# Group-norm statistics of the last stage moved from VectorE to two accumulating ScalarE passes, with all engine orders laid out anew

## What was changed

`channel_statistics` and `group_spread` leave VectorE. ScalarE takes the sum of each channel over the image (`group_sums`) and, with the group's mean from a matmul as bias, the sum of squared deviations (`group_squares`), each as one pass per channel tile with an accumulated output; the elementwise output goes to a tile that nobody reads. Division by the pixel count moves into the scales of two small ScalarE steps. The semaphores are cut accordingly, and `BANKS` says who must be done before a matmul may overwrite the shared convolution banks. The order of calls on every engine and of `RING` is new.

```diff
+            def group_sums(i):
+                act.wait_ge(out_read, 2 * (gate_n(i, 1) + 1))
+                for k in range(MT):
+                    after(act, group_passes, MT * PASSES.index(f"s{i}") + k)
+                    act.activation(unread[:, :], x[:, k, i, :], ACT.Identity, accum_out=sums[:, i, k:k + 1]).then_inc(group_passes, 1)
+            def group_squares(i):
+                act.wait_ge(group_mean_ready, i + 1)
+                after(act, offset_ready, MT * i)
+                act.activation(group_neg[:, :], group_ps, ACT.Copy, scale=-1 / PX).then_inc(group_centred, 1)
+                act.wait_ge(group_centred, i + 1)
+                for k in range(MT):
+                    act.wait_ge(group_passes, MT * PASSES.index(f"q{i}") + k)
+                    act.activation(unread[:, :], x[:, k, i, :], ACT.Square, bias=group_neg[:, k:k + 1],
+                                   accum_out=squares_sum[:, i, k:k + 1]).then_inc(group_passes, 1)
             def group_rstds(i):
...
-                act.activation(spread[:, :], group_ps, ACT.Ln, bias=t.gn_eps[0:MP, :]).then_inc(group_log, 1)
+                act.activation(group_ln[:, :], group_ps, ACT.Ln, bias=t.gn_eps[0:MP, :], scale=1 / PX).then_inc(group_log, 1)
...
             def group_means(i):
-                pe.wait_ge(channel_done, MT * (i + 1))
+                pe.wait_ge(group_passes, MT * (PASSES.index(f"s{i}") + 1))
...
-                pe.matmul(group_ps, t.group_avg, channel[:, i % 2, :, 0], start=True, stop=True).then_inc(group_mean_ready, 1)
+                pe.matmul(group_ps, t.group_avg, sums[:, i, :], start=True, stop=True).then_inc(group_mean_ready, 1)
...
-            def channel_statistics(j, half):
...
-                    dve.bn_stats(stats[:, k, half, :], x[:, k, j, cols(half)]).then_inc(stats_done, 1)
...
-            def group_spread(i):
...
```

The new order of ScalarE has 14 table loads in this stage in place of 10. Part of TensorE's new order:

```diff
             project_gate(2, 0)
             z(3, 0, 0, 1, 2)
+            z(3, 1, 0)
+            project_local(1, 0, 0, 1)
+            project_local(1, TEN, 0, 1)
             project_gate(2, 1)
-            z(3, 1, 0, 1, 2)
-            project_local(1, 0, 0, 1)
-            project_local(1, TEN, 0)
-            project_gate(3, 0)
-            project_local(1, TEN, 1)
-            project_local(1, 1, 0)
-            project_gate(3, 1)
-            project_local(1, 1, 1)
-            group_means(2)
-            group_variances(2)
-            group_means(3)
-            project_local(2, 0, 0)
-            group_variances(3)
...
             convolve(1, 0)
             convolve(1, 1)
+            project_gate(3, 0)
+            z(3, 1, 1, 2)
+            group_means(2)
+            project_local(1, 1, 0, 1)
+            mean(8)
+            group_variances(2)
+            project_gate(3, 1)
...
```

More of the change, by code:

```diff
@@ L1008, in gate_mix_and_project @@
         kernels = sb("kernels", [P, 2, P])
-        stats, channel = sb("stats", [MP, MT, 2, 6]), sb("channel", [MP, 2, MT, 2])
-        group_neg, spread, group_rstd, offset, shift = (
-            sb(what, [MP, MT]) for what in ("group_neg", "spread", "group_rstd", "offset", "shift"))
+        unread, sums, squares_sum = sb("unread", [MP, PX]), sb("sums", [MP, NB, MT]), sb("squares_sum", [MP, NB, MT])
+        group_neg, group_ln, group_rstd, offset, shift = (
+            sb(what, [MP, MT]) for what in ("group_neg", "group_ln", "group_rstd", "offset", "shift"))
         mean_ps, var_ps = psum("mean_ps", [P, NX]), psum("var_ps", [P, NX])
@@ L1031, in gate_mix_and_project @@
         conv_ready, conv_read, turned_ready = sem("conv_ready"), sem("conv_read"), [sem(f"turned_ready{c}") for c in VEC]
-        ema_steps = [sem("ema_w_steps"), sem("ema_h_steps")]
+        ema_steps = [[sem(f"ema_{axis}_steps{i}") for i in range(LAST)] for axis in "wh"]
         mixed_rows, mixed_columns = sem("mixed_rows"), [sem(f"mixed_columns{k}") for k in range(CT)]
@@ L1108, in sum_squares, with spread_weights, blank_borders @@
                 pool.tensor_tensor(sum_square[:, :], sum_square[:, :], square[:, 2, :], ALU.add).then_inc(sum_square_done, 1)
+            def spread_weights():
+                for k in range(len(TAPS)):
+                    pool.tensor_scalar(diag[:, k, :], t.ident, t.conv_w1[:, TEN, k:k + 1], 1.0, ALU.mult, ALU.mult).then_inc(diags, 1)
+            def blank_borders():
+                for c in range(CT):
+                    pool.memset(pad[c][:, :, :], 0.0).then_inc(borders, 1)
             sum_tiles(2)
-            for k in range(len(TAPS)):
-                pool.tensor_scalar(diag[:, k, :], t.ident, t.conv_w1[:, TEN, k:k + 1], 1.0, ALU.mult, ALU.mult).then_inc(diags, 1)
             sum_tiles(3)
+            spread_weights()
             sum_squares(2)
             sum_tiles(4)
+            blank_borders()
+            sum_squares(3)
             sum_tiles(5)
-            for c in range(CT):
-                pool.memset(pad[c][:, :, :], 0.0).then_inc(borders, 1)
-            sum_squares(3)
             sum_tiles(6)
+            sum_tiles(7)
             sum_squares(4)
-            sum_tiles(7)
             sum_squares(5)
@@ L1125, in _ @@
             sum_squares(7)
[L1126 to L1130, removed]
+            sum_tiles(8)
+            sum_tiles(9)
+            sum_squares(8)
+            sum_tiles(10)
+            sum_tiles(11)
+            sum_squares(9)
+            sum_squares(10)
+            sum_squares(11)
+            sum_tiles(12)
+            sum_tiles(13)
+            sum_squares(12)
+            sum_squares(13)
         @block.scalar
@@ L1239, in exchange, with copy_by_pixel @@
                                ).then_inc(turned_ready[c], 1)
-            def copy_by_pixel(i, c, *axes):
+            def copy_by_pixel(i, c, axis, *banks):
                 act.wait_ge(gated, CT * FINAL)
                 after(act, along_h, ON_PE.index((i, c)))
[L1244 to L1249, removed]
+                for bank in banks:
+                    item = pixel_at(i, c, axis, bank)
+                    act.wait_ge(ring_ready, item + 1)
+                    act.activation(by_pixel[:, axis, 4 * bank:4 * bank + 4, :].rearrange("p q c -> p (q c)"), ring[:, item % 2, :],
+                                   ACT.Copy).then_inc(ring_read, 1)
             def copy_along_w(i, c):
@@ L1263, in _ @@
             reciprocal_std(1)
+            load_tables(SILU)
+            silu_z(0, 0, 1, 2)
             scale_output_weights()
+            squares(3)
+            silu_z(0, 1, 0, 1)
+            load_tables(EXP_AND_LN)
             reciprocal_std(2)
             load_tables(SILU)
-            silu_z(0, 1, 0, 1, 2)
+            silu_z(0, 1, 2)
             normalise_for_z(1)
-            squares(3)
-            silu_z(1, 0, 0, 1, 2)
-            squares(4)
             load_tables(EXP_AND_LN)
@@ L1274, in _ @@
             load_tables(SILU)
+            silu_z(1, 0, 0, 1)
+            group_sums(0)
+            silu_z(1, 0, 2)
             silu_z(1, 1, 0)
+            group_squares(0)
+            squares(4)
+            normalise_for_z(2)
+            load_tables(EXP_AND_LN)
+            group_rstds(0)
+            normalise_for_local(0)
             squares(5)
+            load_tables(SILU)
             silu_z(1, 1, 1, 2)
-            normalise_for_z(2)
             load_tables(EXP_AND_LN)
@@ L1282, in _ @@
             reciprocal_std(5)
[L1283 to L1287, removed]
-            reciprocal_std(6)
[L1289 to L1294, removed]
+            pad_half(0, 0, 0)
+            pad_half(0, 0, 1)
+            first_tap(0, 0)
+            squares(7)
+            pad_half(0, TEN, 0)
+            group_sums(1)
+            pad_half(0, TEN, 1)
+            pad_half(0, 1, 0)
+            reciprocal_std(6)
             pad_half(0, 1, 1)
             first_tap(0, 1)
-            load_tables(SILU)
-            silu_z(2, 0, 1)
-            normalise_for_local(1)
             exchange(0, 0)
             finish_conv(0, 0)
+            finish_conv(0, 1)
             exchange(0, 1)
-            finish_conv(0, 1)
+            load_tables(SILU)
+            silu_z(2, 0, 0, 1)
+            group_squares(1)
             silu_z(2, 0, 2)
-            silu_z(2, 1, 0, 1, 2)
+            silu_z(2, 1, 0)
+            load_tables(EXP_AND_LN)
+            group_rstds(1)
+            normalise_for_local(1)
             normalise_for_z(3)
+            reciprocal_std(7)
+            load_tables(SILU)
+            silu_z(2, 1, 1, 2)
             silu_z(3, 0, 0, 1, 2)
[L1308 to L1311, removed]
+            silu_z(3, 1, 0)
+            pad_half(1, 0, 0)
+            pad_half(1, 0, 1)
+            first_tap(1, 0)
+            pad_half(1, TEN, 0)
+            pad_half(1, TEN, 1)
+            group_sums(2)
+            finish_conv(1, 0)
+            exchange(1, 0)
+            finish_conv(1, 1)
+            silu_z(3, 1, 1, 2)
+            group_squares(2)
             pad_half(1, 1, 0)
-            exchange(1, 0)
             pad_half(1, 1, 1)
```

(229 more changed lines are left out.)

184 lines of the change are left out of this document (56 added, 128 removed), and 4 rows, old and new, of the table BANKS.

## What the kernel has to compute

```python
# end of layer 0 (inner width 384)
y = y1 + y2 + y3 + y4
mu = jnp.mean(y, axis=-1, keepdims=True)
var = jnp.mean(jnp.square(y - mu), axis=-1, keepdims=True)
y = (y - mu) * jax.lax.rsqrt(var + 1e-05) * gamma + beta
y = y.reshape(B, H, W, D_INNER) * jax.nn.silu(z)          # z = gn(x) @ W_in[:, D_INNER:]
x = x + y @ W_out

# layer 1
def _gn(v, G=32, eps=1e-5):
    g = v.reshape(B_, H_, W_, G, C_ // G)
    m = jnp.mean(g, axis=(1, 2, 4), keepdims=True)
    s = jnp.var(g, axis=(1, 2, 4), keepdims=True)
    return ((g - m) / jnp.sqrt(s + eps)).reshape(v.shape)

proj = jnp.einsum('bhwd,dc->bhwc', _gn(x), W_in) + b_in   # 192 -> 384
local = depthwise_3x3(proj, conv_w)
lr, rl = ema_scan along w, both ways;  tb, bt = ema_scan along h, both ways
mixed = 0.25 * (lr + rl + tb + bt) + local
normed = (mixed - mu) * jax.lax.rsqrt(var + LN_EPS) * ln_g + ln_b
x = x + jnp.einsum('bhwc,cd->bhwd', normed, W_out) + b_out
```

## The kernel as it stood

| | before |
|---|---|
| median of three runs | 648.77 us |
| profiled execution | 648.35 us, span 646.5 us |
| TensorE (PE) busy | 537.4 us, 83% |
| VectorE (DVE) busy | 537.1 us, 83% |
| ScalarE (ACT) busy | 317.4 us, 49% |
| GpSimd (POOL) busy | 159.6 us, 25% |
| chain that ended last, by engine | PE 41%, DVE 10%, ACT 2%, issue 2%, POOL 1% |

### Its profile

How to read it: one execution, slowest core, us unless ns; L and a number is a source line. 1 busy time by engine, 2 the same in 40 slices (tenths; PEclk the granted TensorE clock), 3 DMA queues, 4 the chain that set the end, 5 groups by cost and what they waited for, 6 DMA issues and landing times.

```text
span 646.5 us, 5045 instructions
## 1 busy us (share of the span) xinstructions
PE 537.4 (83%) x1464; PEld 268.7 (42%) x1464; DVE 537.1 (83%) x564; ACT 317.4 (49%) x472; POOL 159.6 (25%) x126
## 2 busy tenths in 40 slices
PE   7899999466589961758997999996989889686896
PEld 6344444232257730324333444443434454344542
DVE  2999999588877679965796799999999999989463
ACT  3346534269857436646566765335226530644240
POOL 5000000202767502253751200000062205210410
PEclk8899999756655575768997999996989799699899
DMA  9200000000000000053000000000000010000102
GB/s 245 57 1 0 1 1 0 0 0 2 1 1 0 2 3 1 0 123 73 1 0 1 0 0 2 0 1 0 1 1 0 1 49 1 0 1 1 49 12 86
DMA packets 3749, 11.52 MB, mean 18 GB/s; under 512 B 412, under 2 KB 808, under 8 KB 3720
## 3 DMA queue, kind: packets, MB, share of 16 engines
q1 hardware_dynamic: 2960, 9.87, 5.7%
q10 hardware_dynamic: 760, 1.30, 0.8%
HBM read 8.02 MB, written 3.15 MB: 17 GB/s over the span
## 4 chain that ended last, share of the span: by engine, by line
PE 41%; DVE 10%; ACT 2%; issue 2%; POOL 1%; DVEq 0%; ACTq 0%
PE t_out_ps L1414 11%; PE t_conv_ps L1470 7%; PE t_ring L1405 7%; PE t_ring L1455 6%; DVE y L1704 4%; DVE t_ema_h L1710 2%; PE t_var_ps L1396 2%; PE t_conv_ps L1377 2%; PE t_conv_ps L1512 1%; PE t_mean_ps L1383 1%; PE t_out_ps L1392 1%; PE t_conv_ps L1435 1%; PE t_ring L1392 1%; DVE y L1770 1%; DVE t_ema_w L1710 1%
## 5 line engine op out<-in xcount | busy, mean ns | idle before, releaser
L1704 DVE SCALAR_TENSOR_TENSOR y<-t_pad,inner_params,y 128x1024 f32<-128x1024 f32 x64 | 91.8, 1437 | 1.8
L265 DVE SCALAR_TENSOR_TENSOR u<-c_pad,inner_params,u 128x1024 f32<-128x1024 f32 x64 | 82.2, 1284 | 2.2
L1414 PE MATMUL t_out_ps<-y,inner_params 128*96 128x512 f32 x180 | 82.2, 607 | 1.5 <-DVE u L1781 1.5
L1470 PE MATMUL t_conv_ps<-t_pad,t_diag 128*128 128x512 f32 x144 | 63.3, 597 | 0.0
L1098 POOL TENSOR_TENSOR t_sum_y<-y 128x512 f32<-128x512 f32 x12 | 22.9, 1911 | 161.0 <-DVE y L1764 148.5
L196 PE MATMUL c_conv<-c_ten_pad,c_diag 128*128 128x512 f32 x128 | 57.6, 608 | 0.0
L1405 PE MATMUL t_ring<-xz,model_params 96*128 96x512 f32 x96 | 47.0, 633 | 11.9 <-PEq L407 11.2
L1455 PE MATMUL t_ring<-t_xn,model_params 96*128 96x512 f32 x96 | 52.4, 692 | 4.8 <-ACT t_xn L1187 2.7
L1414 PEld LDWEIGHTS t_out_ps<-y,inner_params 128*96 128x96 f32 x180 | 30.0, 168 | 49.4 <-issue 48.9
L550 POOL TENSOR_TENSOR ssm_drive<-ssm_drive,ssm_dtu 128x528 f32<-128x528 f32 (+1 forms) x15 | 38.4, 2561 | 24.7 <-DVE ssm_drive L905 24.7
L721 PE MATMUL ssm_ps_b<-ssm_xd,ssm_half_ident 44*128 44x176 f32 (+2 forms) x36 | 19.4, 638 | 29.6 <-ACT ssm_xd L576 17.2
(11 more groups left out here) (192 smaller groups left out, 1023.5 us busy)
## 6 DMA issues: line engine op xcount, KB each, us to landing
u<-in_x SPq DMA_DIRECT2D x4, 768.0 KB, 10.1
xn<-in_x SPq DMA_DIRECT2D x3, 768.0 KB, 15.4
out<-u SPq DMA_DIRECT2D x3, 768.0 KB, 4.3
inner_params<-in_inner_params SPq DMA_DIRECT2D x1, 769.0 KB, 8.6
out<-u SPq DMA_DIRECT2D x2, 384.0 KB, 3.0
model_params<-in_model_params ACTq DMA_DIRECT2D x2, 288.0 KB, 8.4
xn<-in_x ACTq DMA_DIRECT2D x1, 384.0 KB, 5.4
xn<-in_x SPq DMA_DIRECT2D x1, 384.0 KB, 4.8
```

Source lines behind the costliest of these rows:

```text
L265: dve.scalar_tensor_tensor(out, window, t.conv_w0[:, c, k:k + 1], out, ALU.mult, ALU.add).then_inc(taps_done[c], 1)
L1414: last = pe.matmul(place[:, m, :], w[:, k, m * MP:(m + 1) * MP], part(b, half, k), start=(k == 0), stop=(k == CT - 1))
L1470: last = pe.matmul(conv_ps[:, half, :, :], diag[:, k, :], pad[TEN][:, half * ROWS + di:(half + 1) * ROWS + di, dj:dj + WW], start=(k == 0) ...
L1704: dve.scalar_tensor_tensor(here, window, t.conv_w1[:, c, k:k + 1], here, ALU.mult, ALU.add).then_inc(taps_done[c], 1)
```

## Timing with the edit

New time over old: 0.9706, so faster.

The changed kernel takes 629.13 us (median of four runs, 628.22 to 629.69) beside 648.37 us for the kernel before on the same chip: a ratio of 0.9706, 95% interval 0.9679 to 0.9734, or 19.2 us less. The forecast was 639 us.

What follows compares the result with a forecast made beforehand. VectorE and TensorE were taken to share the limit where the change acts. From 648.8 us, 7 us of late statistics and 3 us for the order came off, 10 us less: 639 us, range 629 to 648.

Steps and rivals of the forecast that it cites:

- Which engines are the limit: From 400 to 550 us VectorE and TensorE share the limit; neither gains alone for long.
- Half of the saving is early and does not come back: Images 0 and 1, statistics at 320 to 360 us: about half of VectorE's 14.2 us, little comes back by itself.
- The late half comes back whole, plus 3 us for the order: Where VectorE is full, 7 us come back whole; the new order fills part of TensorE's 11.7 idle us, 3 us.
- ScalarE has room: ScalarE, busy for half of the span, has room for 25 us: sixteen passes of 19.7 us, table loads of 5.1 us.
- the way to slower: Passes in series before all four images' local projection: 19.7 us added, 14.2 saved, about 655 us; chance of slower 0.09.
- TensorE's busy time was taken as fixed: From 400 to 550 us, a freed VectorE helps only until TensorE's 138.3 of 150 us are the bound.

## Afterwards

### Why the forecast had the direction right and the size wrong

The main cause of the 19.2 us is that the two parts of the change need each other: VectorE loses 16.5 us of work, and the new order is what lets the kernel use it. The forecast added the two parts up as if each stood by itself, and took 10 us. Measured apart:

| time in us | statistics on VectorE | none | on ScalarE |
|---|---|---|---|
| old order | 648.4 (647.3 beside the other kernels) | 644.65 | 669.96 |
| new order | 642.44 | 631.11 | 629.13 |

With the order alone the kernel gains 4.9 us; with the statistics merely left out of the old order it gains 2.6 us. Together that would be 7.5 us. The whole change gains 19.2. That 629.1 us still lies in the forecast's range of 629 to 648 us, at its very end, speaks for the width of the range and not for the sum.

**Which engines are the limit: held for VectorE, as far as it was tried.** The forecast said that VectorE and TensorE share the limit and that neither gains alone for long. In the old order, with every statistic left out, the kernel took 644.65 us, 2.6 us less. In its profiled execution (649.8 us, the longest of six) VectorE was busy 11.2 us less between 360 and 600 us (216.2 for 227.4 us) and its idle time grew by as much. The forecast still let 7 us come back from VectorE alone; 2.6 us did, with all 16.5 us of the work gone.

**Half of the saving is early and does not come back: this step failed.** The forecast put the statistics of images 0 and 1 into 320 to 360 us, where VectorE waits, and counted almost nothing for them. With these two images' statistics done a second time on VectorE, the new kernel took 636.60 us, 7.5 us more than 629.13; with those of images 2 and 3 it took 634.99 us, 5.9 us more. Early work was about as dear as late work. A wait of VectorE of 5.6 us lay in that stretch, but it was a wait for a projection that needed gated data from VectorE: with the load it was still 5.5 us long and ended 3.3 us later. And part of image 1's statistics comes after 360 us, where VectorE is full (362 to 367 us in the kernel before, 366 to 368 us and 393 us with the load). Of the 5.6 us of the load that did lie early, 3.4 us came through to the first tap of the convolution, which started at 363.6 instead of 360.2 us.

**The late half comes back whole, plus 3 us for the order: the form of the sum failed.** The forecast took 7 us for the late statistics and 3 us for the order as terms that stand by themselves. In the new order the removal is worth 642.44 - 629.13 = 13.3 us and not 7; in the old order all of it, early and late, is worth 2.6 us. The order is worth, instead of 3 us, 4.9 us with the statistics on VectorE and 644.65 - 631.11 = 13.5 us without them. Busy shares of the old order told how full the engines were, but not how the two lists would meet once one of them is shorter.

**ScalarE has room: held, under the new order only.** With no statistics on any engine, the new order took 631.11 us, not less than the 629.13 us with sixteen passes, 20.6 us in all, on ScalarE. In the old order the same passes made the kernel slower: 669.96 us, with TensorE standing 26.4 us at the small group matmuls. This is the way to slower that the forecast named, passes in series ahead of the local projection with nothing beside them; it had 655 us for it. In the new order other matmuls stand between the small ones, and of such waits 2.7 us are left.

**TensorE's busy time was taken as fixed: this step failed too.** The forecast held TensorE's 138.3 busy us between 400 and 550 us for a bound and said nothing of its clock. From 280 us on TensorE runs the same 892 matmuls in all these kernels, but not in the same time: it is busy for 323.6 us in the kernel before, 323.3 us with the statistics left out of the old order, 319.5 us with the order alone, and 310.0 us after. Its idle time falls from 42.9 us before to 36.9 us after. So of the 19.6 us between the two profiled spans, 13.6 us stand in matmuls that run shorter and 6.0 us in closed gaps; the granted clock of this stretch is 0.92 before and 0.97 after. With the statistics of images 2 and 3 done a second time on VectorE it is the same from the other side: against the kernel after, the span is 6.5 us longer, TensorE's busy time 5.9 us and its idle time 0.6 us. One place in the kernel before, in order of time:

```profile
416.74 5.31 PE L1455 MATMUL t_ring<-t_xn,model_params 96*128 96x512 f32 x12
...
439.43 0.33 PE L1447 MATMUL t_conv_ps<-t_spread,model_params 96*96 96x2 f32 x2 [1.83 <-DVE t_spread L1696]
...
443.26 3.78 PE L1455 MATMUL t_ring<-t_xn,model_params 96*128 96x512 f32 x4 [2.65 <-ACT t_xn L1187]
...
447.07 8.63 PE L1455 MATMUL t_ring<-t_xn,model_params 96*128 96x512 f32 x12
455.54 15.62 PE L1470 MATMUL t_conv_ps<-t_pad,t_diag 128*128 128x512 f32 x36
```

TensorE waited 1.8 and 2.7 us around image 2's group norm, the granted clock was 0.66 from 440 to 460 us, and twelve matmuls of 96 x 512 then took 8.6 us where twelve of the same line took 5.3 us at 417 us, at the full clock, 2.4 GHz. After, TensorE does not wait between 430 and 460 us, and the clock from 440 to 460 us is 1.00. The Trainium skill says in "TensorE: Matmul & The Clock Gate", section "What's actually happening", that a clock gate passes a part of the pulses according to how busy the array has been; the trace agrees (0.66 after waits, 1.00 without). No run separated the clock from the closed gaps: whether the higher clock brings the gain, or only follows from waits that went for another reason, is open. So is which calls of the new order matter most. Image 1's convolution at 423 us for 456 us is the visible difference, but with the statistics put back on VectorE in the new order it came at 431 us and the kernel gained only 4.9 us; the orders were only tried as a whole.

### What to carry to other kernels

When two engines are both full, work taken off one and a change of the order of the other may be worth little apart and much together; here they were worth 2.6 and 4.9 us apart and 19.2 us together, so try the two apart and together before judging either. Idle time of an engine is not free room if the engine that it waits for is waiting for it in turn: of 5.6 us put where VectorE waited, 3.4 us came through. A step that moves to an engine with a longer path needs other work placed between it and its reader: the same move cost 22.6 us in one order and gained 13.3 us in another. And the busy time of an engine whose clock varies is no fixed bound: the same 892 matmuls took 323.6 us before and 310.0 us after.

### What the runs showed of the hardware

An accumulating pass of ScalarE over 96 x 1024 elements took 1,053 ns (sum) or 1,148 ns (square with a bias), and each was followed by a read-out instruction of 187 ns; with it a pass takes 1,240 or 1,335 ns, beside 1,233 ns for the plain one with scale and bias. VectorE's taps (the steps of the 3 x 3 convolution) are slow beside GpSimd's adds. In the kernel after, two such adds (start us, us):

```profile
367.03 1.89 POOL L1108 TENSOR_TENSOR t_sum_square<-t_square 128x512 f32<-128x512 f32 x1 [7.94 <-PE t_var_ps L1464]
369.00 2.13 POOL L1110 TENSOR_TENSOR t_sum_square<-t_sum_square,t_square 128x512 f32<-128x512 f32 x1
```

and the chain of waits at the same time:

```profile
366.50 1.30 DVE y L1747
367.82 2.19 DVE y L1747
370.04 2.19 DVE y L1747
```

The tap that began 0.5 us ahead of the adds takes 1.30 us, the next two take 2.19 us each. Of the 64 taps after, the 45 that no GpSimd instruction overlaps took 1.26 to 1.29 us each. The change left this alone: the 64 taps took 91.8 us before and 92.6 us after.
